# Adding the diagonal mask of the row maxima on VectorE instead of TensorE, in an attention kernel

## The chip, the cores and the metric

The kernel runs on one core of one Trainium2 chip. The metric is device time in microseconds (us), lower is better.

## The reference

One layer: x is normalised (`xn`), goes through an attention and a gated side branch, and the result is `x + s * g`. The change lies in the attention:

```python
# B = 2, S = 2048, HIDDEN = 1024, N_HEADS = 32, N_KV = 8, Q_PER_KV = 4, HEAD_DIM = 32
qkv = jnp.einsum('bsh,oh->bso', hidden_states, w_qkv) + b_qkv
...
q = _rope(q, cos, sin); k = _rope(k, cos, sin)
mask = _blocksparse_mask(S)   # blocks of 64: causal, and (i-j < 16 or (j+1) % 8 == 0)
scores = jnp.einsum('bqhd,bkhd->bhqk', q, k) * SM_SCALE
scores = jnp.where(mask[None, None], scores, jnp.finfo(scores.dtype).min)
probs = jax.nn.softmax(scores, axis=-1)
ctx = jnp.einsum('bhqk,bkhd->bqhd', probs, v).reshape(B, S, HIDDEN)
out = jnp.einsum('bsh,oh->bso', ctx, w_dense) + b_dense
```

## The kernel before, in words

There are three stages, one after the other: `project` (q, k, v and the normalised x), `attend` (the attention) and `finish` (output matrices, gate, result). In `attend` a *group* is one batch entry and one key head with its 4 query heads; there are 16 groups, and a loop of 8 passes (`STEPS2`) takes two in each pass.

For a stable softmax the kernel needs the maximum of each query row before it takes exponentials. So each score is computed twice. The first time the queries are on the partitions: TensorE (PE) writes a *bank* of up to 512 scores of a row into one of 3 PSUM buffers (`MAXB`, `max_bank`, L1407) and VectorE (DVE) takes the maximum along the row (`take`, L1312). `fold` (L1317) joins the pieces of a row, `max_row` (L1414) turns the maxima and `row` (L1324) puts them out for a DMA (L1158) that places them as an extra row of `q_stack`. The second time the keys are on the partitions and the maximum is already subtracted by that extra row (`scores`, L1428); ScalarE (ACT) takes the exponential (L1275). `products` (L1439) multiplies the probabilities with v, GpSimd (POOL) adds probabilities of several key blocks (L1232, L1236), and `sums` (L1463) sums them over the keys on PE.

A bank of the maxima covers 128 queries and a piece of their keys. Where that piece ends at the diagonal, keys later than the query must not count. Before the change PE adds a mask of -1e30 in the same PSUM bank by one further matmul, of an identity with `mask_q`, 128 columns for each head in the bank; the same is done with `mask_late` for the oldest block of the window. By `max_banks` one pass of the loop has 220 banks, of which 108 have the diagonal mask:

| masked banks in one pass | heads in the bank | columns of a head | masked tiles (heads x banks) |
|---|---|---|---|
| 80 | 1 | 512 | 80 |
| 16 | 1 | 384 | 16 |
| 8 | 2 | 256 | 16 |
| 4 | 4 | 128 | 16 |

That is 128 masked tiles in a pass. Ahead of the loop stands a *lead* of 57 banks of the first group, 30 of them masked (16 of one head with 512 columns, 8 of one head with 384, 4 of two heads, 2 of four), with 40 masked tiles.

PE takes banks, scores, products and sums in an order that `attention_order` writes out once, before the kernel is built. It walks through the work with modelled costs (`pe_time`, the `MAX_...` and `EXP_...` constants) and puts next what it reckons to be ready: a bank needs the buffer that was read three banks ago, a score one of 3 score buffers. All engines follow this order, and semaphores enforce what it supposes: `max_full` says that a bank is written, `max_read` that it has been read.

Of the kernel before, what the change touches and what calls it, by code (L numbers as in the profile page):

```python
# [5 lines left out]
ALU = mybir.AluOpType  # L6
# [3 lines left out]
BF16 = mybir.dt.bfloat16  # L10
# [3 lines left out]
P = 128  # L14
B, S, D = 2, 2048, 1024
KC = D // P
N_KV, QH, HD = 8, 4, 32
# [40 lines left out]
TO_NARROW, TO_WIDE = 95.0, 98.0  # L58
AFTER_PE, AFTER_OTHERS, SETTLE = 200.0, 130.0, 70.0
EXP_FIXED, EXP_COLUMN = 107.0, 0.844  # L60
MAX_FIXED, MAX_COLUMN = 68.0, 1.04
ADD_FIXED, ADD_COLUMN = 175.0, 8.52
COPY_OUT, TURN_DVE, SPLIT_POOL, PLACING = 540.0, 700.0, 1300.0, 4000.0

# [92 lines left out]
def bank_columns(bank):  # L157
    return len(bank["heads"]) * sum(w for _, w in bank["pieces"])
# [3 lines left out]
    return max(SHORTEST, columns * COLUMN + ISSUE)  # L162


def narrow_time(columns):

    return 2 * (2 * columns * COLUMN + 6) + 40


def pe_time(kind, item):  # L170
    if kind == "bank":
        masked = {None: 0, "diagonal": P * len(item["heads"]), "late queries": QH * BLK}[item["mask"]]
        return (sum(len(item["heads"]) * stream_time(w) for _, w in item["pieces"])
                + (stream_time(masked) if masked else 0))
    if kind == "scores":
        _, _, n, diagonal, far = item
        return stream_time(BLK * n) + (stream_time(P) if diagonal else 0) + (stream_time(BLK * far) if far else 0)
    if kind == "row":
        return 2 * (2 * P * COLUMN + 6)
    if kind == "values":  # L180
        return narrow_time(BLK * item[2])
    if kind == "sums":
        _, span, _, direct = item
        return sum(narrow_time(w) for w in ([span[1]] if span else []) + [w for _, _, w in direct])
    raise ValueError(kind)


def attention_order():
# [50 lines left out]
    while at < len(scores) or pos < len(stream) or values or sums or rows:  # L239
# [82 lines left out]
        elif kind == "bank":  # L322
            g, (_, m) = stream[pos]
            pos += 1
            pe += pe_time("bank", m)
            dve = max(dve, pe + AFTER_PE) + MAX_FIXED + MAX_COLUMN * bank_columns(m)
            read.append(dve + SETTLE)
            taken += bank_columns(m)
            order.append(("bank", g, m))
            if ending and ending[0][0] == "invert":  # L330
                _, s, c, piece = ending[0]
                if piece == 1 or totals[s, c] <= dve + 500:
                    order.append(ending.pop(0))
                    dve = max(dve, totals[s, c] + SETTLE) + TURN_DVE + (0 if piece == 0 else 450)
                    totals[s, c] = dve + SETTLE
            if ending and ending[0][0] == "split":
                _, s, c = ending[0]
                order.append(ending.pop(0))
                pool = max(pool, totals[s, c], contexts[s, c]) + SPLIT_POOL
                split_done = pool + SETTLE  # L340
        elif kind == "row":
            _, g, c = rows.pop(0)
            pe += pe_time("row", None)
            dve = max(dve, pe + AFTER_PE) + 200
            read.append(dve + SETTLE)
            order.append(("row", g, c))
            to_place.discard((g, c))
            placed[g, c] = dve + PLACING
        elif kind == "values":
            _, s, c, i, u = values.pop(0)  # L350
            n = unit_at[s, c, i]
            pe += pe_time("values", u)
            users[n] -= 1
            free[n] = max(free[n], pe + AFTER_PE)
            last = i == len(key_units(c)) - 1
            order.append(("values", s, c, i, u, last))
            if last:
                order.append(("context", s, c))
                act = max(act, pe + AFTER_PE, split_done) + COPY_OUT
                context_free = contexts[s, c] = act + SETTLE  # L360
        else:
            _, s, c, which, group = sums.pop(0)
            pe += pe_time("sums", group)
            if group[2]:
                add_free.append(pe + AFTER_PE)
            for m in {d[0] for d in group[3]}:
                n = unit_at[s, c, m]
                users[n] -= 1
                free[n] = max(free[n], pe + AFTER_PE)
            last = which == len(sum_groups(c)) - 1  # L370
            order.append(("sums", s, c, which, group, last))
            if last:
                order.append(("totals", s, c))
                act = max(act, pe + AFTER_PE, split_done) + COPY_OUT
                sum_free = totals[s, c] = act + SETTLE
                ending += [("invert", s, c, piece) for piece in range(2)] + [("split", s, c)]
# [670 lines left out]
def attend(nc, ctx_parts, q_stack, k_stack, v_slot, qk_loaded, load_group, load_first_weights,  # L1047
# [17 lines left out]
    with ExitStack() as ctx:  # L1065
# [6 lines left out]
        ones = sb("ones", [P, HD], F32)  # L1072
        partial = [sb(f"partial{i}", [P, NCH, 3, QH * (TG // P)], F32) for i in range(2)]
        top = [sb(f"top{i}", [P, NCH, QH * (TG // P)], F32) for i in range(2)]
        shift_row = [sb(f"shift_row{i}", [QH * (TG // P), P], F16) for i in range(2)]
        probs = [sb(f"probs{i}", [P, QH, TG], F32) for i in range(PROBRING)]
        added = [sb(f"added{i}", [P, QH, TG], F32) for i in range(ADDRING)]
# [9 lines left out]
        max_full = sem("max_full")  # L1087
        max_read = sem("max_read")
        folded = sem("folded")
        row_placed = [sem(f"row_placed{i}") for i in range(2)]  # L1090
        score_full = sem("score_full")
        prob_done = sem("prob_done")
# [203 lines left out]
        def _(dve):  # L1296
            for i in range(2):
                nc.vector.memset(partial[i][:, :, :, :], LOWEST).then_inc(set_up, 1)
            nc.vector.memset(ones[:, :], 1.0).then_inc(set_up, 1)
            dve.sem_inc(max_read, MAX0)  # L1300
            dve.wait_ge(set_up, 5)

            def take(r, k, bank, slot):

                t, c = bank["t"], bank["t"] // TILES
                heads = bank["heads"]
                w = sum(x for _, x in bank["pieces"])
                dve.wait_ge(max_full, r * BANKS + k + 1)

                dst = partial[slot][:, c, bank["seg"], heads[0] * TILES + t % TILES:heads[-1] * TILES + t % TILES + 1:TILES]  # L1310
                src = MAXB[k % MAXRING][:, 0:len(heads) * w].rearrange("p (h w) -> p h w", w=w)
                nc.vector.tensor_reduce(dst, src, AX.X, ALU.max).then_inc(max_read, 1)  # L1312

            def fold(r, k, c, slot):
# [57 lines left out]
        def _(pe):  # L1372
            pe.sem_inc(values_done, VAL0)
            pe.sem_inc(summed, SUM0)
            pe.wait_ge(set_up, 5)

            def wait_max_bank(r, k):

# [6 lines left out]
            def max_bank(r, k, bank, slot):  # L1385
# [11 lines left out]
                                    k_stack[slot][0:STACK, start:start + width]))  # L1397
                        at += width
                whole = dst[:, 0:len(bank["heads"]) * w].rearrange("p (h w) -> p h w", w=w)
                if bank["mask"] == "diagonal":  # L1400
                    mms.append((whole[:, :, w - P:w], ident_bf[:, :],
                                mask_q[:, :].unsqueeze(1).to_broadcast([P, len(bank["heads"]), P])))
                elif bank["mask"] == "late queries":
                    mms.append((whole[:, :, 0:BLK], ident_bf[:, :],
                                mask_late[:, :].unsqueeze(1).to_broadcast([P, QH, BLK])))
                for m, (o, a, b) in enumerate(mms):
# [727 lines left out]
```

## Time and profile before

| | |
|---|---|
| median of 3 runs | 3035.96 us (3034.25 to 3041.17) |
| the profiled execution | 3031.39 us, its span 3029.6 us |
| PE busy / DVE busy in the span | 93% / 71% |
| ACT busy / POOL busy in the span | 50% / 56% |
| `attend` | from about 655 to 2317 us of the span |

"Busy" of PE takes in the time in which a matmul is still on its way through the array, so that following matmuls overlap; the distance from start to start is what one of them costs. "PEld" is the loading of the stationary operand, beside the matmuls. What stands in brackets behind a row is the idle time of the engine before it, and what ended it. The granted clock is given as a share of full speed: 1.00 is 2.4 GHz and 0.50 is 1.2 GHz.

### The profile page before, as it was taken

Reading aid. Unit: us, or ns where it says so; the run is one execution under the profiler, and the core shown is the slowest. Engines: PE = TensorE matmul, PEld = TensorE weight load, DVE = VectorE, ACT = ScalarE, POOL = GpSimd, SP = SyncE. Lnnn points to the kernel's source line nnn. Section 1 sums busy time; section 2 is a strip of 40 time slices with the busy share of each in tenths; the row PEclk is TensorE's granted clock in tenths of the full one; section 3 lists DMA queues with packets and bytes.
Section 4 is the critical chain, followed back from the end, with each engine's and each line's share of the span. In section 5 each row is a group of like instructions: output and inputs, shape, how many; then the busy total and the mean of one; then the engine's idle time right before and its main releaser. Section 6 shows DMA issues by size and latency. Waiting matters only on the chain. (4 is left out here: it accounts for less than half of the span.)

```text
span 3029.6 us, 64976 instructions
## 1 busy us (share of the span) xinstructions
PE 2820.9 (93%) x20799; PEld 1340.0 (44%) x20799; DVE 2139.9 (71%) x3608; ACT 1502.2 (50%) x3242; POOL 1710.7 (56%) x698
## 2 busy tenths in 40 slices
PE   4999999959999999999999999999996999988888
PEld 2555555514444444444444444444443444433333
DVE  5878788767767767767677677676776786666564
ACT  3333333215666666666566666666664333333222
POOL 0333333317878878978788789787895222222222
PEclk9999999969999999999999999999998999999999
DMA  8444443334220221122112201220221333464454
GB/s 266 143 137 143 137 144 120 102 72 135 42 36 16 45 42 24 30 39 45 27 24 45 43 16 34 43 45 16 35 42 62 112 112 112 165 222 170 168 187 149
DMA packets 142842, 268.78 MB, mean 89 GB/s; under 512 B 17249, under 2 KB 58337, under 8 KB 140578
## 3 DMA queue, kind: packets, MB, share of 16 engines
q1 hardware_dynamic: 119458, 214.10, 25.9%
q10 hardware_dynamic: 23040, 50.34, 4.6%
q8 instruction: 185, 3.03, 0.4%
q14 instruction: 159, 1.30, 0.1%
HBM read 155.06 MB, written 109.05 MB: 87 GB/s over the span
## 5 line engine op out<-in xcount | busy, mean ns | idle before, releaser
L1312 DVE TENSOR_REDUCE partial<-bank 128x1 f32<-128x512 f32 (+4 forms) x1817 | 1101.9, 662 | 383.4 <-PE bank L1407 381.2
L1275 ACT ACTIVATE probs<-bank 128x512 f32<-128x512 f32 (+6 forms) x2368 | 995.8, 488 | 533.1 <-PE bank L1428 495.6
L1232 POOL TENSOR_TENSOR added<-probs 128x2048 f32<-128x2048 f32 (+3 forms) x176 | 606.5, 3450 | 255.7 <-ACT probs L1275 211.1
L1428 PE MATMUL bank<-q_stack,k_stack 97*128 97x512 f16 (+6 forms) x2368 | 706.0, 329 | 27.7 <-issue 21.3
L1407 PE MATMUL bank<-k_stack,q_stack 96*128 96x512 f16 (+4 forms) x2633 | 664.3, 316 | 36.2 <-DMA v_slot<-v_parts 33.7
L1236 POOL TENSOR_TENSOR added<-added,probs 128x2048 f32<-128x2048 f32 (+2 forms) x208 | 664.4, 3194 | 13.2
L2001 PE MATMUL bank<-w_first,mats 128*128 128x512 f16 x2496 | 572.0, 389 | 63.1 <-DVE p L1873 45.3
L1439 PE MATMUL bank<-probs,v_slot 128*32 128x512 f32 (+6 forms) x4736 | 467.9, 489 | 2.9 <-ACT probs L1275 2.9
L1723 POOL TENSOR_TENSOR result<-tile,shared 128x512 f32<-128x512 f32 x128 | 166.5, 1307 | 528.2 <-DVE tile L1869 291.7
L2001 PEld LDWEIGHTS bank<-w_first,mats 128*128 128x128 f16 x2496 | 246.5, 100 | 382.6 <-issue 57.4
L699 POOL TENSOR_TENSOR rotated<-by_cos,by_sin 128x512 f32<-128x512 f32 x80 | 137.1, 1714 | 436.6 <-DVE by_sin L941 436.6
L1428 PEld LDWEIGHTS bank<-q_stack,k_stack 97*128 97x128 f16 x2368 | 226.9, 98 | 301.6 <-ACT probs L1275 105.2
L1407 PEld LDWEIGHTS bank<-k_stack,q_stack 96*128 96x128 f16 x2633 | 211.4, 99 | 268.8 <-DVE partial L1312 104.9
L1023 PE MATMUL bank<-xt_hi,w_hi 128*128 128x512 f16 x640 | 244.2, 382 | 13.9 <-DVE natural_z L922 13.9
L1023 PE MATMUL bank<-xt_lo,w_hi 128*128 128x512 f16 x640 | 244.0, 381 | 0.0
L1023 PE MATMUL bank<-xt_hi,w_lo 128*128 128x512 f16 x640 | 243.7, 381 | 0.0
L1428 PE MATMUL bank<-mask_k,ident_bf 128*128 128x128 bf16 x1024 | 211.5, 224 | 0.0
L1407 PE MATMUL bank<-mask_q,ident_bf 128*128 128x128 bf16 (+2 forms) x894 | 209.6, 234 | 0.0
L1439 PEld LDWEIGHTS bank<-probs,v_slot 128*32 128x32 f32 x4736 | 111.3, 108 | 175.0 <-ACT probs L1275 92.1
L1873 DVE SCALAR_TENSOR_TENSOR tile<-bank,p 128x512 f32<-128x512 f32 x96 | 65.8, 688 | 146.4 <-PE bank L2008 82.1
L1463 PE MATMUL bank<-added,ones 128*32 128x512 f32 (+3 forms) x1408 | 149.1, 491 | 12.5 <-POOL added L1236 12.3
L796 ACT ACTIVATE raw<-bank,bqk 128x512 f32<-128x512 f32 x80 | 54.9, 686 | 206.8 <-PE bank L1023 197.7
(154 smaller groups left out, 2987.4 us busy)
## 6 DMA issues: line engine op xcount, KB each, us to landing
q_stack<-q_parts SPq DMA_DIRECT2D x102, 256.0 KB, 9.5
xin<-x ACTq DMA_DIRECT2D x32, 512.0 KB, 7.0
xt_parts<-xt_f SPq DMA_DIRECT2D x64, 256.0 KB, 2.1
ctx_parts<-scaled SPq DMA_DIRECT2D x64, 256.0 KB, 2.0
quarters<-ctx_parts SPq DMA_DIRECT2D x32, 512.0 KB, 3.8
dense_parts<-result ACTq DMA_DIRECT2D x64, 256.0 KB, 2.0
quarters<-xt_parts SPq DMA_DIRECT2D x32, 512.0 KB, 6.1
shared<-dense_parts SPq DMA_DIRECT2D x32, 512.0 KB, 4.9
```

Source lines behind the costliest of these rows:

```text
L699: nc.gpsimd.tensor_tensor(rotated[f % 2][:, :], by_cos[f % 2][:, :], by_sin[f % 2][:, :], ALU.add).then_inc(rotated_done, 1)
L1023: mm = nc.tensor.matmul(dst[:, 0:width], stay, move, start=(k == 0 and m == 0), stop=(k == KC - 1 and m == 2))
L1232: nc.gpsimd.tensor_tensor(dst, of(members[0]), of(m), ALU.add).then_inc(units_added, 1)
L1236: nc.gpsimd.tensor_tensor(dst, dst, of(m), ALU.add).then_inc(units_added, 1)
L1275: nc.scalar.activation(probs[PROB_SLOT[unit]][:, h, 0:BLK * n], SCOREB[SCORE_SLOT[k]][:, 0:BLK * n], ACT.Exp, scale=SM_SCALE).then_inc(pro ...
L1312: nc.vector.tensor_reduce(dst, src, AX.X, ALU.max).then_inc(max_read, 1)
L1407: last = nc.tensor.matmul(o, a, b, start=(m == 0), stop=(m == len(mms) - 1), skip_group_check=True)
L1428: last = nc.tensor.matmul(o, a, b, start=(m == 0), stop=(m == len(mms) - 1), skip_group_check=True)
L1439: last = nc.tensor.matmul(CTXB[h * HD:(h + 1) * HD, at:at + BLK * n], v_slot[s][:, j, :], probs[PROB_SLOT[unit]][:, h, 0:BLK * n], start=( ...
L1463: last = nc.tensor.matmul(SUMB[h * HD:(h + 1) * HD, start:start + width], ones[:, :], src[:, h, at:at + width], start=(n == 0 and x == 0), ...
L1723: nc.gpsimd.tensor_tensor(result[n][:, :], tile[n][:, :], add[:, col_of(n) * OUTW:(col_of(n) + 1) * OUTW], ALU.add).then_inc(result_done, 1)
L2001: mm = nc.tensor.matmul(bank[:, :], mats[g % 2][part][:, k, m, at * P:(at + 1) * P], weights_at[:, k, half, :], start=(start and k == 0 an ...
```

## The change

For a bank with the diagonal mask PE no longer issues the mask matmul. VectorE adds the mask and takes the maximum in one operation, `tensor_tensor_reduce`, which adds a second operand, writes the sum back to the PSUM bank and puts the maximum into `accum_out`. This operation gives one maximum, so a bank with several heads takes one operation for each head, where `tensor_reduce` took one for the whole bank. The mask is widened to 512 columns in SBUF (`mask_wide`: zeros, then `mask_q`), and a tile of `w` columns takes the last `w` of them. A semaphore `diagonals`, for which nobody waits, is incremented ahead of the operations of each such bank. Banks with `mask_late` stay as they are. The planner's costs follow: no mask time on PE, `MASK_FIXED` for each masked tile on DVE; so the written-out order can change too.

```diff
-MAX_FIXED, MAX_COLUMN = 68.0, 1.04
+MAX_FIXED, MAX_COLUMN, MASK_FIXED = 68.0, 1.04, 90.0
...
+def read_time(bank):
+    parts = len(bank["heads"]) if bank["mask"] == "diagonal" else 1
+    return parts * (MAX_FIXED + (MASK_FIXED if bank["mask"] == "diagonal" else 0)) + MAX_COLUMN * bank_columns(bank)
...
-        masked = {None: 0, "diagonal": P * len(item["heads"]), "late queries": QH * BLK}[item["mask"]]
+        masked = {None: 0, "diagonal": 0, "late queries": QH * BLK}[item["mask"]]
...
-            dve = max(dve, pe + AFTER_PE) + MAX_FIXED + MAX_COLUMN * bank_columns(m)
+            dve = max(dve, pe + AFTER_PE) + read_time(m)
...
+        mask_wide = sb("mask_wide", [P, PSUM_BANK], BF16)
...
+        diagonals = sem("diagonals")
...
+            nc.vector.memset(mask_wide[:, 0:PSUM_BANK - P], 0.0)
+            nc.vector.tensor_copy(mask_wide[:, PSUM_BANK - P:PSUM_BANK], mask_q[:, :]).then_inc(set_up, 1)
             dve.sem_inc(max_read, MAX0)
-            dve.wait_ge(set_up, 5)
+            dve.wait_ge(set_up, 6)
...
+                if bank["mask"] == "diagonal":
+                    dve.sem_inc(diagonals, 1)
+                    for i, h in enumerate(heads):
+                        col = h * TILES + t % TILES
+                        last = nc.vector.tensor_tensor_reduce(src[:, i, :], src[:, i, :], mask_wide[:, PSUM_BANK - w:PSUM_BANK],
+                                                              1.0, LOWEST, ALU.add, ALU.max,
+                                                              accum_out=partial[slot][:, c, bank["seg"], col:col + 1])
+                    last.then_inc(max_read, 1)
+                    return
                 nc.vector.tensor_reduce(dst, src, AX.X, ALU.max).then_inc(max_read, 1)
...
-            pe.wait_ge(set_up, 5)
+            pe.wait_ge(set_up, 6)
...
-                if bank["mask"] == "diagonal":
-                    mms.append((whole[:, :, w - P:w], ident_bf[:, :],
-                                mask_q[:, :].unsqueeze(1).to_broadcast([P, len(bank["heads"]), P])))
-                elif bank["mask"] == "late queries":
+                if bank["mask"] == "late queries":
```

## Rows read from the trace of the kernel before

**Rows 1.** The page: busy times, and the span in 40 slices.

```profile
span 3029.6 us, 64976 instructions
PE 2820.9 (93%) x20799; PEld 1340.0 (44%) x20799; DVE 2139.9 (71%) x3608; ACT 1502.2 (50%) x3242; POOL 1710.7 (56%) x698
...
PE   4999999959999999999999999999996999988888
```

**Rows 2.** Windows: one loop pass, ten us of the lead, and four dense stretches.

```profile
core 0: us, PE busy (x) PEld busy (x) DVE busy (x) ACT busy (x) POOL busy (x), PEclk, DMA share, GB/s
892.00:1096.00 204.00, 198.60 (x1848) 93.31 (x1848) 148.12 (x261) 133.28 (x313) 168.07 (x56) 0.98 0.19 34
665.00:675.00 10.00, 10.00 (x27) 2.31 (x26) 9.98 (x18) 0.00 (x0) 0.00 (x0) 0.50 0.01 2
912.00:922.00 10.00, 10.00 (x90) 4.93 (x90) 9.41 (x17) 7.39 (x17) 9.92 (x4) 1.00 0.09 30
962.00:972.00 10.00, 10.00 (x84) 4.05 (x83) 8.82 (x17) 7.60 (x16) 7.10 (x3) 1.00 0.01 2
1012.00:1022.00 10.00, 10.00 (x89) 4.82 (x92) 8.96 (x16) 7.14 (x17) 9.92 (x4) 1.00 0.21 77
1062.00:1072.00 10.00, 10.00 (x67) 3.64 (x66) 8.45 (x16) 6.34 (x14) 9.92 (x4) 1.00 0.01 2
```

**Rows 3.** Timeline of PE: first matmul of passes 2 and 8, last stall of pass 1.

```profile
888.29 1.08 PE L1463 MATMUL bank<-added,ones 128*32 128x256 f32 x8 [1.53 <-POOL added L1236]
892.24 0.61 PE L1428 MATMUL bank<-q_stack,k_stack 97*128 97x512 f16 x1 [2.44 <-issue]
2116.83 0.61 PE L1428 MATMUL bank<-q_stack,k_stack 97*128 97x512 f16 x1 [3.33 <-issue]
```

**Rows 4.** Timeline of PE inside a pass: banks and scores back to back.

```profile
1305.00 0.38 PE L1407 MATMUL bank<-k_stack,q_stack 96*128 96x512 f16 x1
1305.22 0.22 PE L1407 MATMUL bank<-mask_q,ident_bf 128*128 128x128 bf16 x1
1305.28 0.33 PE L1428 MATMUL bank<-q_stack,k_stack 97*128 97x384 f16 x1
```

**Rows 5.** Waits of PEld from 700 to 2296 us: total, times, longest.

```profile
PEld bank L1407 <- DVE partial L1312: 81.7, 165, 0.9
```

**Rows 6.** Groups of instructions by form: busy, mean ns; idle before, and its end.

```profile
L1407 PE MATMUL bank<-mask_q,ident_bf 128*128 128x128 bf16 x792 | 177.0, 223 | 0.0
L1312 DVE TENSOR_REDUCE partial<-bank 128x1 f32<-128x512 f32 x1449 | 916.6, 682 | 337.9 <-PE bank L1407 336.7
L1312 DVE TENSOR_REDUCE partial<-bank 128x4 f32<-128x256 f32 x66 | 27.3, 414 | 0.0
L847 DVE TENSOR_TENSOR xt_lo<-bank,xt_hi 128x512 f16<-128x512 f32 x64 | 43.5, 680 | 14.0 <-ACT xt_hi L745 13.9
L835 DVE MEMSET rstd<- 128x4 f32 x8 | 0.5, 62 | 0.0
L1880 DVE TENSOR_SCALAR shared<-shared 128x2 f32<-128x2 f32 x1 | 0.2, 170 | 0.0
```

**Rows 7.** Timeline of DVE: five reduces in a row.

```profile
1332.27 3.08 DVE L1312 TENSOR_REDUCE partial<-bank 128x1 f32<-128x512 f32 x5 [1.91 <-PE bank L1407]
```

**Rows 8.** Timeline of DVE and POOL in `project`, side by side.

```profile
300.00 1.76 POOL L699 TENSOR_TENSOR rotated<-by_cos,by_sin 128x512 f32<-128x512 f32 x1 [3.77 <-DVE by_sin L941]
300.56 1.75 DVE L949 SCALAR_TENSOR_TENSOR out_half<-stages,out_half 128x512 f16<-128x512 f32 x1
301.73 1.71 POOL L705 TENSOR_TENSOR stages<-stages 128x512 f32<-128x512 f32 x1
302.24 0.68 DVE L847 TENSOR_TENSOR xt_lo<-bank,xt_hi 128x512 f16<-128x512 f32 x1
```

**Rows 9.** One line's instructions: duration min/median/max, for L847 and L939.

```profile
L847 DVE TENSOR_TENSOR xt_lo<-bank,xt_hi x64: 676/678/692, 27.3 to 553.9; 128x512 f16<-128x512 f32 x64
L939 DVE TENSOR_TENSOR by_cos<-raw,table x80: 676/693/1781, 75.8 to 625.6; 128x512 f32<-128x512 f32 x80
L939 DVEq FUSED_REGOPS  x3: 57/65/65, 73.5 to 362.9; - x3
```

**Rows 10.** Timeline of DVE and waits of PE around the start of `attend`.

```profile
637.70 0.09 DVE L1299 MEMSET ones<- 128x32 f32 x1
...
PE bank L1407 <- DMA v_slot<-v_parts: 33.7, 1, 33.7
```

## The prediction

> **What bounds the kernel now.** I read the page first. PE is busy for 93% of the span and in nearly every slice of the attention for nine tenths or more; DVE has 71% [rows 1]. Only `attend` changes, so I then read one pass of its loop in the windows: in 204 us PE is busy 198.6, DVE 148.1, POOL 168.1 and ACT 133.3 [rows 2]. The passes are alike: the first score of pass 2 starts at 892.24 and that of pass 8 at 2116.83, which is six passes of 204.1 us [rows 3]. PE's visible idle time in a pass is little: 2.4 to 3.3 us at the turn of the loop and 1.5 us for POOL's last addition [rows 3]. A busy PE could still be slow, so I looked at the starts. Inside a pass a matmul of 512 columns starts at 1305.00, the mask matmul at 1305.22 and the next score at 1305.28 [rows 4]: each starts when the one before has sent its columns, at full clock, and nothing else decides. The 223 ns that the groups give for a mask matmul [rows 6] is its way through the array and not its price; its price is the distance to the next start. So PE's stream of columns bounds the passes, and DVE has 204.1 - 148.1 = 56 us of air in each.
>
> The lead is different. Between 665 and 675 us DVE is busy 9.98 of 10 us, with the clock of PE at 0.50, which is 1.2 GHz [rows 2]. There VectorE is the bound, and what is taken from PE is worth nothing.
>
> **PE: the mask matmul goes.** 512 columns take 0.22 us from start to start, so 128 take 0.055, and the mask row agrees (0.06, read to a hundredth) [rows 4]. In a pass there are 96 masked banks of one head, 8 of two and 4 of four: 96 x 0.055 + 8 x 0.11 + 4 x 0.22 = 7.1 us. Eight passes: -56.8 us. By the rounded 0.06 it would be 7.5 us a pass, -60. In the lead PE's saving is hidden behind DVE: 0. Its weight load (the identity) runs beside matmuls and goes with it; the next load has the bank's own matmul to hide behind, as other loads have now: 0.
>
> **DVE: a tensor_reduce becomes tensor_tensor_reduce.** The trace has no such operation, so I bound it. Five reduces of 512 columns in a row take 3.08 us, the last of them 0.68: (3.08 - 0.68) / 4 = 0.600 us from start to start [rows 6, 7]. The 256-column form is 267 ns shorter than the 512 one, 1.04 ns a column [rows 6], which leaves 600 - 512 x 1.04 = 68 ns fixed. The nearest row for the main part is L847, which reads a PSUM bank and an SBUF operand: 680 ns for 512 columns against 682 for the reduce [rows 6]. So streaming the mask costs nothing. What is new is the writing out of the maximum at the end of the operation. From below: nothing, since the present reduce writes its maximum too within its 682 ns. From above: a whole tiny operation and no overlap with what follows, 170 ns (L1880) and the 80 ns by which reduces overlap now (682 - 600), together 250 ns. Between these I take a tiny operation that overlaps like the others, 170 - 80 = 90 ns; the smallest operation of all, a memset of 62 ns [rows 6], says that it may be less. The Trainium skill (VectorE: DVE Perf Modes, section on two Vector instructions with no wait between them) says that an operation which also writes out its accumulator is two instructions, the main one and an accumulator read; no row here shows it, and the page has no duration for the second.
>
> Per pass: 128 masked tiles x 0.09 = 11.5 us, and 20 operations more for the banks with several heads (8 banks with one more, 4 with three more), 20 x 0.068 = 1.4 us. The Trainium skill (same page, section on the TRN2 errata) gives each VectorE operation that reads PSUM 120 cycles of 0.96 GHz, 125 ns, beyond its columns; by that the 20 would cost 2.5 us, 1.1 more a pass. DVE goes from 148.1 to 161.0 us in a pass that should shrink to about 197 to 198: 82% busy. It stays under PE, and the waits of PE for it are what it can cost. From 700 to 2296 us 165 loads of L1407 waited for a reduce [rows 5], some 20.6 in a pass, and 108 of 220 banks are masked: if every such wait behind a masked bank becomes 0.09 longer and none is absorbed, 20.6 x 0.49 x 0.09 = 0.9 us a pass, 7.3 in all. I take all of it. From below it is 0, if the new order has other work there.
>
> `sem_inc(diagonals)` is the sequencer's: the nearest row is 57 to 65 ns [rows 9]. It runs while DVE is still at the bank before, so 0; with that cover gone it is 108 x 0.06 = 6.5 us of DVE a pass, still 30 us under PE. Nobody waits for it.
>
> **The lead.** DVE is the bound, so its price is paid whole: 40 masked tiles x 0.09 = 3.6, and 10 operations more x 0.068 = 0.7: +4.3 us (0.7 to 10.7 by the bounds).
>
> **Set-up.** A memset and a copy behind the memset of `ones` at 637.70: under half a us, while PE then waits 33.7 us for a load by DMA [rows 10]. 0. The order changes because the planner's costs do. The same units of work are in it, and I count no gain or loss of it beyond the waits. Behind a longer masked read stand, on DVE, the fold, the inversions of the sums and the row for the placing DMA; these lie far from their users, and cost 0 while DVE has 36 us of air.
>
> **The sum.** 3031.4 (the profiled execution) - 56.8 + 7.3 + 4.3 = 2986.2. The median of the runs lies 4.6 above the profiled one, so the forecast for a median is 2990.8, say 2991 us.
>
> **Rivals.** *The operation is dear and DVE decides in dense stretches.* At 250 ns DVE has 148.1 + 32 + 1.4 = 181.5 us in a pass, 33.4 more, or 1.6 for each 10 us. The four densest stretches shown stand at 9.41, 8.96, 8.82 and 8.45 [rows 2]; 1.6 more makes them 2.2 us too full in all. The planner reckons 90 and can't route around it. With waits of 20.6 x 0.49 x 0.25 = 2.5, a pass loses 4.7, eight 38, the lead 10.7: 3031.4 - 56.8 + 38 + 10.7 = 3023, a median of 3028. For it: the operation is unseen. Against: two thirds of DVE's idle stays.
>
> *Slower than before: the write-back to PSUM halves the rate.* The new operation reads and writes the same bank, and no row shows DVE writing PSUM at all. If each masked column takes 1.04 ns more, a pass with 80 x 512 + 16 x 384 + 8 x 512 + 4 x 512 = 53,248 such columns has 161.0 + 55.4 = 216 us of DVE: the passes are 12.3 longer (98 us), the lead 14.9 + 4.3: 3031 + 98 + 19 = 3149, a median of 3153. It decides from (204.1 - 161.0) / 53,248 = 0.8 ns a column. Against it: operations that write SBUF run at the same 680 ns whatever they read.
>
> *VectorE and GpSimd get into each other's way.* POOL is busy 168 of 204 us. Beside POOL an operation with two SBUF operands took 1.75 us (L949, and up to 1781 ns for L939), but L847, with one operand in PSUM, took 0.68 beside POOL's L705 and never more than 692 ns [rows 8, 9]. The new operation is of L847's kind. If it did happen the time would be that of the rival before. I give both 0.09 together.
>
> *POOL takes part of it back.* POOL would be 168 / 198 = 85% busy, and PE already waits 1.5 us for its last addition [rows 3]. If half of the 7.1 us goes there: 3031.4 - 28.4 + 4.3 + 4.6 = 3012. If all of it goes, nothing changes.
>
> *The mask matmul was free.* Excluded by its starts [rows 4], unless PE's places are refilled with waits: then 3036, and 3040 with the lead's 4.3.
>
> **How the numbers follow.** Forecast 0.66, the dear operation 0.11, half given back to POOL 0.09, no change (all given back) 0.05, slower by PSUM or POOL's port 0.09. The range goes from 2974 (no price and no waits: 3031.4 - 56.8 = 2974.6) to 3022, which takes in the half given back and a price of some 200 ns; the forecast's own is 2974 to 3000. A measurement of this kernel can tell 0.2%, 6 us. Faster (below 3030): 0.66 + 0.09 + 0.07 of the dear case = 0.82. Same: 0.03 of the dear case and 0.05 = 0.08. Slower: 0.09 and 0.01 = 0.10.
>
> **What would show it.** L1407 rows of `mask_q` gone, and the next matmul 0.22 us behind a 512-column bank. Passes of 197 to 198 us. A DVE main part near 680 ns with something of 60 to 170 ns behind it, and 0.69 us from start to start. DVE near 161 us a pass; the lead longer by 4 us. Wrong it would be by a main part of over 1.1 us, by PEld waits for L1312's successor well over 100 us, by a longer stall for POOL at the end of a pass, or by a fall of the granted clock.

## The result, and the profile after

| | us |
|---|---|
| kernel before | 3037.15 median of 4 runs (3034.25 to 3041.17) |
| changed kernel | 3015.53 median of 4 runs (3012.98 to 3015.89) |
| ratio | 0.9926, 95% interval 0.9909 to 0.9943 |
| forecast | 2991, range 2974 to 3022 |

The kernel is faster by 0.7%, clear of the interval, and the time lies in the range, but the gain is 21.6 us where some 45 were forecast. The profiled execution took 3012.98 us. From the first matmul of `attend` to the first of `finish` it is 655.06 to 2300.76 us against 654.59 to 2323.09 before, 22.8 us shorter; `finish`, whose instructions are the same, took 710.4 us against 706.5, and in the other runs below 707.7 to 712.3. So that is scatter, and the question is why `attend` gave 22.8 and not 45.

The page of the changed kernel answers to [rows 1]:

```profile
span 3011.2 us, 65326 instructions
PE 2799.4 (93%) x19905; PEld 1258.8 (42%) x19905; DVE 2204.4 (73%) x4844; ACT 1500.0 (50%) x3242; POOL 1711.3 (57%) x698
```

894 matmuls and their loads are gone, and the busy time of DVE rose by 64.5 us. The windows of its pass 2 and of ten us of the lead answer to [rows 2]:

```profile
core 0: us, PE busy (x) PEld busy (x) DVE busy (x) ACT busy (x) POOL busy (x), PEclk, DMA share, GB/s
891.62:1092.17 200.55, 194.60 (x1740) 82.91 (x1741) 155.66 (x408) 132.84 (x313) 167.70 (x57) 0.99 0.20 35
665.00:675.00 10.00, 9.10 (x24) 2.00 (x22) 9.93 (x34) 0.00 (x0) 0.00 (x0) 0.50 0.00 1
```

DVE has 155.7 us in a pass, less than the 161.0 forecast, and 45 us of air are left. The lead is DVE's as before. From its first matmul to the first score of pass 1 it takes 35.99 us (655.06 to 691.05), against 34.04 before (654.59 to 688.63): 1.95 us more, where 4.3 were forecast. The timeline of PE, with the first matmul of passes 2 and 8 and the last stall of pass 7, answers to [rows 3]:

```profile
891.62 0.60 PE L1445 MATMUL bank<-q_stack,k_stack 97*128 97x512 f16 x1 [3.48 <-issue]
...
2091.97 0.64 PE L1480 MATMUL bank<-added,ones 128*32 128x256 f32 x8 [1.45 <-POOL added L1244]
2095.94 0.60 PE L1445 MATMUL bank<-q_stack,k_stack 97*128 97x512 f16 x1 [3.11 <-issue]
```

Six passes take 1204.3 us, 200.7 each against 204.1. A pass gained 3.4 us where 6.2 were forecast. The stalls between the passes are about the old ones.

What the new operation costs is read from the groups by form and from the timeline of DVE in the lead, where it has work all the time [rows 6, 7]:

```profile
L1327 DVE CUSTOM_DVE_ANT_0 bank<-bank,mask_wide 128x512 f32<-128x512 f32 x656 | 440.8, 712 | 79.7 <-PE bank L1424 77.4
L1327 DVE DVE_READ_ACCUMULATOR2_ANT partial<- 128x1 f32 x1064 | 150.0, 141 | 0.0
```

```profile
660.39 0.73 DVE L1327 CUSTOM_DVE_ANT_0 bank<-bank,mask_wide 128x512 f32<-128x512 f32 x1
661.04 0.14 DVE L1327 DVE_READ_ACCUMULATOR2_ANT partial<- 128x1 f32 x1
661.04 0.73 DVE L1327 CUSTOM_DVE_ANT_0 bank<-bank,mask_wide 128x512 f32<-128x512 f32 x1
661.69 0.14 DVE L1327 DVE_READ_ACCUMULATOR2_ANT partial<- 128x1 f32 x1
```

The operation is two instructions, as the Trainium skill has it (VectorE: DVE Perf Modes, section on two Vector instructions with no wait between them). But the accumulator read of 141 ns starts together with the next main part, and hides behind it. From start to start a masked tile takes 0.65 us against 0.60 for the reduce: its price is 0.05 us, not 0.09.

So both prices were no worse than forecast, PE's matmuls are gone, and still 2.8 us a pass are missing. The waits of PEld from 700 to 2296 us answer to [rows 5]:

```profile
PEld bank L1445 <- ACT probs L1283: 162.4, 392, 0.8
...
PEld bank L1424 <- DVE partial L1327: 98.2, 164, 1.0
...
PEld bank L1424 <- DVE partial L1332: 44.7, 119, 0.8
```

Loads of banks waited 142.9 us for VectorE, where it was 81.7. Such a wait is covered where a matmul is still on its way: the waits of PE itself, which count idle time alone, have no row for VectorE in this kernel (they stand below, behind the controls). So it isn't lost time by itself; but it says that PE now more often arrives before its partner.

The second thing that changed is the order. Counted in the orders that the planner writes, PE changes 103 times a pass between wide matmuls (banks, scores) and narrow ones (rows, products, sums) before, and 131 times after. What a change costs is seen in the timeline of PE in the kernel before:

```profile
1313.08 0.22 PE L1407 MATMUL bank<-mask_q,ident_bf 128*128 128x128 bf16 x1
1313.23 0.42 PE L1439 MATMUL bank<-probs,v_slot 128*32 128x128 f32 x8
```

The narrow matmul starts 0.15 us behind one of 128 columns, which would take 0.055: about 0.1 us for the change. 28 more of them are some 2.7 us a pass, by chance just what is missing. That was the first theory, and it fell.

### The profile page after: what moved, and what is told of

It is laid out like the page before. It is cut to its first block and busy times, and to the rows that moved or that the text cites. A ratio compares the mean times of both kernels' runs of the same rounds, so it can differ in the third digit from the quotient of the medians.

```text
span 3011.2 us, 65326 instructions
## 1 busy us (share of the span) xinstructions
PE 2799.4 (93%) x19905; PEld 1258.8 (42%) x19905; DVE 2204.4 (73%) x4844; ACT 1500.0 (50%) x3242; POOL 1711.3 (57%) x698
## 5 line engine op out<-in xcount | busy, mean ns | idle before, releaser
L1445 PE MATMUL bank<-q_stack,k_stack 97*128 97x512 f16 (+6 forms) x2368 | 696.4, 330 | 28.5 <-issue 21.8
L1332 DVE TENSOR_REDUCE partial<-bank 128x1 f32<-128x512 f32 (+2 forms) x923 | 576.0, 663 | 186.6 <-PE bank L1424 185.5
L1327 DVE CUSTOM_DVE_ANT_0 bank<-bank,mask_wide 128x512 f32<-128x512 f32 (+3 forms) x1064 | 601.3, 613 | 124.0 <-PE bank L1424 120.2
L1424 PE MATMUL bank<-k_stack,q_stack 96*128 96x512 f16 (+4 forms) x2633 | 641.1, 317 | 37.5 <-DMA v_slot<-v_parts 34.5
L1456 PE MATMUL bank<-probs,v_slot 128*32 128x512 f32 (+6 forms) x4736 | 487.6, 491 | 2.9 <-ACT probs L1283 2.9
L1424 PEld LDWEIGHTS bank<-k_stack,q_stack 96*128 96x128 f16 x2633 | 200.7, 99 | 321.7 <-DVE partial L1327 115.3
L1456 PEld LDWEIGHTS bank<-probs,v_slot 128*32 128x32 f32 x4736 | 99.4, 108 | 154.4 <-ACT probs L1283 100.8
```

What stands on the lines that cost most here:

```text
L1327: last = nc.vector.tensor_tensor_reduce(src[:, i, :], src[:, i, :], mask_wide[:, PSUM_BANK - w:PSUM_BANK], 1.0, LOWEST, ALU.add, ALU.max, ...
L1424: last = nc.tensor.matmul(o, a, b, start=(m == 0), stop=(m == len(mms) - 1), skip_group_check=True)
L1445: last = nc.tensor.matmul(o, a, b, start=(m == 0), stop=(m == len(mms) - 1), skip_group_check=True)
L1456: last = nc.tensor.matmul(CTXB[h * HD:(h + 1) * HD, at:at + BLK * n], v_slot[s][:, j, :], probs[PROB_SLOT[unit]][:, h, 0:BLK * n], start=( ...
```

## The experiments

All ratios are to runs of the kernel before on the same chip. "Pass" is the mean of six, from the first score of pass 2 to that of pass 8, as above. It is read from one profiled execution of each kernel, and such an execution lies up to 6.4 us from the median of its kernel (E12; that of E5 lies 6.2 below its own). So a difference of half a us a pass is not clear of scatter.

| run | operations | order | us | ratio (95%) | pass |
|---|---|---|---|---|---|
| before | mask on PE | old | 3033 to 3037 | 1 | 204.1 |
| changed | mask on DVE | new | 3015.5 | 0.9926 (0.9909 to 0.9943) | 200.7 |
| E1 | mask on DVE | old | 3033.4 | 1.0003 (0.9994 to 1.0012) | 203.6 |
| E2 | mask on PE | new | 3051.5 | 1.0065 (1.0051 to 1.0079) | 205.7 |
| E3 | mask on DVE | MASK_FIXED 50 | 3008.6 | 0.9913 (0.9900 to 0.9927) | 200.3 |
| E4 | no mask | old | 3006.8 | 0.9905 (0.9890 to 0.9920) | 200.1 |
| E5 | mask on DVE | tuned | 2997.1 | 0.9878 (0.9863 to 0.9893) | 198.3 |
| E6 | mask on PE | tuned | 3043.3 | 1.0029 (1.0019 to 1.0040) | 204.8 |
| E7 | no mask, DVE reads half | old | 2995.0 | 0.9869 (0.9851 to 0.9887) | 199.7 |
| E8 | mask on DVE and a filler | old | 3053.3 | 1.0063 (1.0048 to 1.0079) | 205.9 |
| E9 | no mask, POOL adds half | old | 2973.9 | 0.9807 (0.9792 to 0.9822) | 196.7 |
| E10 | no mask, ACT does half | old | 2986.5 | 0.9850 (0.9835 to 0.9865) | 198.3 |
| E11 | as E5, lead's masks on PE | tuned | 2993.1 | 0.9868 (0.9853 to 0.9883) | 198.4 |
| E12 | mask on DVE | banks ahead | 3021.1 | 0.9962 (0.9949 to 0.9976) | 202.5 |
| E13 | mask on PE, POOL adds half | old | 3023.2 | 0.9974 (0.9961 to 0.9986) | 203.0 |
| E14 | mask on PE, ACT does half | old | 3026.1 | 0.9976 (0.9965 to 0.9987) | 202.9 |
| E15 | mask on DVE, POOL adds half | new | 2998.0 | 0.9880 (0.9863 to 0.9896) | 198.8 |
| E16 | mask on DVE, ACT does half | new | 3005.0 | 0.9905 (0.9888 to 0.9921) | 199.7 |

**E1: the new operations in the old order.**

```diff
-        masked = {None: 0, "diagonal": 0, "late queries": QH * BLK}[item["mask"]]
+        masked = {None: 0, "diagonal": P * len(item["heads"]), "late queries": QH * BLK}[item["mask"]]
...
-            dve = max(dve, pe + AFTER_PE) + read_time(m)
+            dve = max(dve, pe + AFTER_PE) + MAX_FIXED + MAX_COLUMN * bank_columns(m)
```

> The changed kernel with the order of the kernel before: only the two cost functions of the planner are as before, so the written-out order is that of before, entry for entry. Theory 'order': the changed kernel lost about 3.7 us a pass because its own order switches PE between the wide matmuls (banks, scores) and the narrow ones (rows, products, sums) 131 times in a pass instead of 103, at some 0.095 us each (1313.08 to 1313.23 in the trace of before, less 0.055 for the mask's columns). Then this kernel has passes of 197 to 198 us and a time of 2990 to 2998 us. Rival 'longer reads': PE waits for the longer reads of VectorE; with an order not made for them it waits more, so 3015 us or more, passes of 200.7 us or more.

3033.4 us, a ratio of 1.0003: with the order held, the change is worth nothing, as the rival "longer reads" had it. The theory of the switches is refuted, since 28 fewer of them didn't help. For these operations the new order does no damage: without it there is no gain. The windows of its pass 2 and its waits of PEld from 900 to 2100 us (for the kernel before the one row there is 60.9 us, below):

```profile
894.06:1097.63 203.57, 195.88 (x1741) 86.61 (x1741) 154.40 (x408) 132.40 (x313) 167.47 (x57) 0.98 0.19 34
```

```profile
PEld bank L1424 <- DVE partial L1327: 97.3, 253, 1.0
...
PEld bank L1424 <- DVE partial L1332: 38.0, 106, 0.8
```

And the kernel before in the same stretch:

```profile
PEld bank L1407 <- DVE partial L1312: 60.9, 123, 0.9
```

Waits of a bank for its buffer went from 123 to 359, from 60.9 to 135.3 us.

**E2: the old operations in the new order.** The same two cost functions, carried into the kernel before.

> The kernel before (mask matmul on PE, tensor_reduce on VectorE) with the order of the changed kernel. Theory 'order': 28 switches more a pass at 0.095 us are 2.7 us, and some more waits: passes of 206.5 to 208 us, 3055 to 3068 us. Rival 'longer reads': the order costs nothing by itself, so within 5 us of 3037.

3051.5 us, 18 slower; a pass is 1.6 longer. The new order doesn't suit the old operations, and a pass grows by less than the 2.7 us of 28 switches at 0.1. Why is not shown: from 900 to 2100 us loads waited longer than before, 82.5 us against 60.9 for VectorE (banks) and 165.0 against 145.7 for ACT. Neither theory had its number.

**E3: the measured price in the planner.**

```diff
-MAX_FIXED, MAX_COLUMN, MASK_FIXED = 68.0, 1.04, 90.0
+MAX_FIXED, MAX_COLUMN, MASK_FIXED = 68.0, 1.04, 50.0
```

> The changed kernel with the planner's MASK_FIXED at 50 ns, which is what the trace after shows (0.650 us from start to start against 0.600). The order changes again, with 129 switches a pass. Theory 'order' (switches count): about the same as the changed kernel, 3010 to 3016. Rival 'wrong cost': the planner's 90 ns is what spoils the order; with the right cost 2990 to 3000.

3008.6 us, between the two expectations. Its interval overlaps that of the changed kernel, and a pass is only 0.4 us shorter: the wrong cost in the planner isn't where most of the time went.

**E4: no diagonal mask at all, old order.** The kernel before without the mask matmul; the maxima cover later keys too.

```diff
-                if bank["mask"] == "diagonal":
-                    mms.append((whole[:, :, w - P:w], ident_bf[:, :],
-                                mask_q[:, :].unsqueeze(1).to_broadcast([P, len(bank["heads"]), P])))
-                elif bank["mask"] == "late queries":
+                if bank["mask"] == "late queries":
```

> The kernel before, in its own order, with the diagonal mask of the row maxima left out: no mask matmul on PE, and the plain tensor_reduce on VectorE, so the maxima also cover later keys. It shows what PE's side is worth by itself. By the price of 0.055 us for 128 columns: 7.1 us a pass, passes of 197.0 us, 2976 to 2984 us in all. If the mask matmuls were filled with waits, less than half of that: above 3008. The distance to the changed operations in the same order is the price of VectorE's side: 5 to 10 us by the theory 'order', over 30 by 'longer reads'.

3006.8 us, again between the two expectations, and passes of 200.1: even with nothing added on VectorE, 4.0 of the 7.1 us come out. 3.1 us of a pass are lost before VectorE's price is paid. This is the run on which the prediction's main step falls. E1 is 3.4 us a pass above it, for 154.4 - 147.7 = 6.7 us more of DVE's work in it:

```profile
891.06:1091.41 200.35, 192.61 (x1741) 86.45 (x1741) 147.72 (x260) 131.43 (x313) 167.72 (x57) 0.98 0.20 35
```

Half of what VectorE got came out as PE's time, though VectorE is idle for 49 us in each pass of E1. The waits of loads of banks for VectorE in E4, from 900 to 2100 us, lie between those of the kernel before (123) and of E1 (359):

```profile
PEld bank L1404 <- DVE partial L1312: 80.9, 195, 1.1
```

**E8: a filler on VectorE.** E1 with one more memset ahead of the reads of each masked bank. The wait in front of it is for a read four banks back.

```diff
                     dve.sem_inc(diagonals, 1)
+                    if not isinstance(r, int) or k >= 4:
+                        dve.wait_ge(max_read, MAX0 + r * BANKS + k - 3)
+                    nc.vector.memset(filler[k % 4][:, :], 0.0)
```

> The changed operations in the order of before, with one more small operation on VectorE, a memset of 128 x 64, ahead of the reads of each masked bank (108 in a pass; about 0.1 us each, some 10 us of VectorE a pass, by the 85 ns of the 128 x 32 memset in the trace of before). It measures how much of VectorE's added time comes out as PE's. Theory 'the masked banks stand where VectorE sets the pace': about half or more of it, passes 5 us or more longer than 203.6, 3070 us or more. Rival 'VectorE has air in each pass (some 48 us) and hides it': under 3045 us.

3053.3 us, between the two expectations. The windows of its pass 2:

```profile
894.46:1100.30 205.84, 196.92 (x1740) 86.71 (x1740) 159.78 (x516) 132.58 (x313) 167.75 (x56) 0.98 0.19 34
```

DVE has 5.4 us more than in E1, and not the 10 that the expectation reckoned with, since the memsets overlap with their neighbours: in the lead, where VectorE is the bound, 30 of them add 1.64 us (37.63 against 35.99), 0.055 each. A pass is 2.3 longer, 0.43 of it, where E1 against E4 gave 3.4 / 6.7 = 0.51. With 46 us of air in the pass, close to half of every us added at the masked banks is paid.

**E7, E9, E10: who takes PE's 3.1 us in E4?** Each is E4 with one partner relieved. In E7 VectorE reads the first half of each formerly masked tile. In E9 GpSimd adds only the first half of each addition. In E10 ACT takes the exponential of only the first half of each tile of scores. In E9 and E10 the other halves hold values set beforehand or left from earlier tiles; the memsets for it, ahead of the loop, are not shown in the diffs. E7:

```diff
+                if bank["mask"] == "diagonal":
+                    src = src[:, :, 0:w // 2]
                 nc.vector.tensor_reduce(dst, src, AX.X, ALU.max).then_inc(max_read, 1)
```

E9, then E10:

```diff
                 m, start, width = steps[j]
+                width = width // 2
...
-                        nc.scalar.activation(probs[PROB_SLOT[unit]][:, h, 0:BLK * n], SCOREB[SCORE_SLOT[k]][:, 0:BLK * n],
+                        nc.scalar.activation(probs[PROB_SLOT[unit]][:, h, 0:BLK * n // 2], SCOREB[SCORE_SLOT[k]][:, 0:BLK * n // 2],
```

> As the run with no mask in the order of before, and VectorE takes the maximum of only the first half of each formerly masked tile, so that 88 tile-banks of a pass are up to 0.27 us shorter; half of the columns of these banks are left out of the maxima. It tells who made PE wait when PE's masks were gone (a pass of 200.1 us, where 197.0 was due). If VectorE: the 3 us come back, passes of 197 to 198, 2980 to 2990 us. If ACT (the score buffers) or POOL holds PE: as before, 3003 to 3010 us.

> As the run with no mask in the order of before, and GpSimd adds only the first half of the columns of each addition (half of the probabilities are left out of the sums; the other half of the buffer holds ones). Halving the reads of VectorE left the passes at 199.7 us against 200.1 with no mask and 197.0 due by the columns. If GpSimd's additions hold PE (two more stalls of 0.7 us a pass stand in that trace than in the one of before), the passes fall to 198 or below, the time by 15 us or more to below 2992 us. If ACT holds PE, they stay at 199.5 or more.

> As the run with no mask in the order of before, and ACT takes the exponential of only the first half of each tile of scores (the other half of the probabilities is left out and holds earlier values), so that each score buffer is free some 0.2 us earlier. If the score buffers hold PE: passes of 198.5 us or below. If only GpSimd does: within 0.5 of 200.1 us.

E7: 2995.0 us, between its expectations, but its passes are 199.7, only 0.4 below E4, though DVE has 24 us less to do in each:

```profile
884.25:1083.39 199.14, 191.28 (x1740) 85.64 (x1741) 123.79 (x260) 131.26 (x314) 167.75 (x57) 0.98 0.20 35
```

So in the passes VectorE is not what holds PE in E4. What its whole time gains beyond them is in part the lead, where VectorE is the bound: 28.6 us (653.16 to 681.75) against 33.0 in E4 (656.79 to 689.79), 4.4 shorter. That its `attend` also starts 3.6 us earlier is scatter of the stage ahead. E9: 2973.9 us and passes of 196.7. GpSimd's relief doesn't act through VectorE, which is busy 147.6 us in pass 2 of E9 and 147.7 in that of E4. E10: 2986.5 us and passes of 198.3. Both are what the expectations gave for "it holds PE", but the same relief may help the kernel before too, so they need controls.

**E13, E14: the controls.** The same two edits in the kernel before.

> The control for the run with no mask and half of GpSimd's additions (passes of 196.7 us): the kernel before, masks on PE, with the same half of each addition left out. If GpSimd is what swallowed PE's saving in the old order, this kernel only loses the 1.5 us stall at the end of each pass (202.4 to 203 us) and the masks are worth 6 us or more between the two. If the relief speeds both up alike, its passes are about 200.7 us and the masks are worth 4 us with GpSimd relieved too.

> The control for the run with no mask and half of ACT's exponentials (198.3 us): the kernel before with the same half left out. If ACT holds PE only when the masks are gone: 203.5 us or more, masks worth 5 us or more. If alike: about 202.3 us, masks worth 4.

With GpSimd relieved on both sides the masks are worth 203.0 - 196.7 = 6.3 us a pass, nearly the 7.1 of their columns, and 3023.2 - 2973.9 = 49 us of the whole. That is what the expectation of E13 gave for "GpSimd is what swallowed PE's saving". With ACT relieved on both sides they are worth 202.87 - 198.33 = 4.5, between the expectations of E14. With neither, 4.0. So of the 3.1 us that don't come out in E4, GpSimd's additions take 2.3. ACT takes 0.5, which is no more than the scatter of a pass; by the ratios of the whole times (0.9976 and 0.9850, against 1 and 0.9905) the masks are worth 38 us with ACT relieved and 29 without, about 1.2 a pass more. So ACT's part is small and its size open. The two were never relieved together, so that their parts add up isn't shown either. The waits of PE itself say where, first in the kernel before, from 700 to 2290 us, then in E4 in the same stretch, then in E9 up to 2260 us:

```profile
PE bank L1463 <- POOL added L1236: 10.7, 7, 1.5
PE bank L1428 <- ACT probs L1275: 3.3, 8, 0.4
```

```profile
PE bank L1460 <- POOL added L1236: 17.7, 16, 1.5
PE bank L1460 <- POOL added L1232: 7.0, 16, 0.5
PE bank L1425 <- ACT probs L1275: 6.7, 16, 0.5
```

```profile
PE bank L1428 <- ACT probs L1276: 6.7, 16, 0.5
PE bank L1463 <- POOL added L1237: 3.7, 8, 0.5
```

Idle time of PE for GpSimd rose from 10.7 to 24.7 us with the masks gone, in stalls that weren't there before, and fell to 3.7 with half of the additions. In the kernel before with half of the additions (E13) it is 3.2. This stall of E4 has no counterpart in the kernel before:

```profile
1040.66 1.06 PE L1460 MATMUL bank<-added,ones 128*32 128x512 f32 x8 [0.69 <-POOL added L1236]
```

These stalls belong to E4, where PE has no mask and VectorE nothing more. With VectorE's longer reads (E1) they are nearly gone again: one stall a pass is left, and eight short ones of 1.8 us together. The same view of E1, then of the changed kernel:

```profile
PE bank L1480 <- POOL added L1244: 10.7, 7, 1.5
PE bank L1424 <- DVE partial L1327: 8.6, 29, 0.4
PE bank L1445 <- ACT probs L1283: 6.7, 16, 0.5
```

```profile
PE bank L1480 <- POOL added L1244: 11.8, 15, 1.5
PE bank L1445 <- ACT probs L1283: 4.8, 24, 0.2
```

In the old order VectorE takes GpSimd's place as the one that PE waits for. In the new order no wait of PE itself is for VectorE, and loads of banks waited for it 107.1 us from 900 to 2100 us, against 135.3 in E1.

**E15, E16: the same relief in the changed kernel, in its own order.**

> The changed kernel in its own order (200.7 us a pass) with half of each addition of GpSimd left out. If GpSimd holds PE there as in the old order with no mask: 197.5 us or below. If the new order got round it: 199 us or more, only the 1.4 us stall at the end of the pass gone.

> The changed kernel in its own order with the exponential of only the first half of each tile of scores. Loads of scores waited 162 us for ACT there, against 104 in the kernel before. If ACT is what holds PE in the new order: 198.5 us or below. If not: 200 us or more.

GpSimd's relief gives 200.7 - 198.8 = 1.9 us a pass, where it gives the kernel before 204.1 - 203.0 = 1.1: GpSimd takes 0.8 of the change's saving there, not 2.3. E15 and E16 both stand between their two expectations. ACT's relief gives 1.0, and gives the kernel before 1.2: in the new order ACT takes nothing more than it did, as far as a pass can tell. So GpSimd and ACT hold back less of the saving in the changed kernel than in E4. What they hold in E1 (the same operations as the changed kernel, in the old order) wasn't run.

**E5, E6, E12: other orders.** E5 has the new operations, E6 the old ones, both with orders found by moving the balance between banks and scores and the moment at which they count as ready; E12 pushes the banks ahead instead. No engine's instructions differ, only their order.

```diff
-        now = {kind for kind, ready in options.items() if ready <= pe}
+        now = {kind for kind, ready in options.items() if ready <= pe + (20 if kind in ("bank", "scores") else 0)}
...
-        late = at == len(scores) or taken * span < n_scores * total
+        late = at == len(scores) or taken * span < (n_scores - 4000) * total
```

(E5; E6 has 100 ns for banks, 20 for scores and - 2250; E12 has + 1000 and no ns. E5 and E12 have MASK_FIXED 50.)

> The changed kernel with another written-out order: MASK_FIXED at 50, banks held back by 4,000 columns against the scores (late compares with n_scores - 4000), and banks and scores counted as ready 20 ns early. Same operations; 118 switches between wide and narrow matmuls in a pass, where the changed kernel has 131 and the run with MASK_FIXED 50 has 129. Theory 'the order decides how much of PE's saving is kept': 10 switches fewer at 0.1 us and fewer waits, passes of 197 to 198.5 us (200.3 with MASK_FIXED 50), 2985 to 2998 us in all. Rival 'VectorE's reads hold PE whatever the order': 3005 to 3012, as with MASK_FIXED 50.

> The kernel before (mask on PE) with an order found in the same way: banks held back by 2,250 columns, banks counted as ready 100 ns and scores 20 ns early. It asks whether a better order alone is worth as much as the change. Theory 'both': the order gives the old operations some 1 us a pass, 3022 to 3030 us, and the new operations stay ahead by 20 us and more when both have a good order. Rival 'it is all order': within 10 us of the new operations with their tuned order.

> The changed operations with a third order: MASK_FIXED 50 and banks pushed ahead by 1,000 columns (n_scores + 1000). The operations are the same; 125 switches a pass against 129 with MASK_FIXED 50 alone. Theory 'how well the order fits decides, not the number of switches': the planner's own end of a pass is 3.3 us later than that with MASK_FIXED 50, so passes of 202 to 204.5 us and 3022 to 3040 us, with all or most of the change's gain gone. Rival 'the number of switches decides': 0.4 us a pass less, 3003 to 3008 us.

E5: 2997.1 us, 18 us faster than the changed kernel with the same work, and with E11 the fastest of the kernels that leave no work out. E12: 3021.1 us, just below its range. Three orders of the same operations span 3021 to 2997 us, as much as the change itself brought; with the old order (E1, 3033) it is 36 us. They have 125, 129 and 118 switches (E12, E3, E5): E12 has fewer than E3 and is 12 us slower, so the number of switches doesn't decide. E6: 3043.3 us, 8 slower than before and slower than expected, with 93 switches, the fewest of all. So it isn't shown what the best order of the old operations would give; one order tuned for them was run, and it was slower, where the one tuned for the new operations was faster.

**E11: the lead.** E5 with the masks of the lead on PE (`isinstance(r, int)` chooses).

> The new operations in the tuned order, but in the lead ahead of the loop the masks stay on PE. VectorE sets the lead's pace: 40 masked tiles x 0.05 and 10 operations x 0.068 are 2.7 us. PE sends there at 1.2 GHz, 0.43 us for 512 columns and 0.11 for the mask, under VectorE's 0.60. So the lead is 2 to 3 us shorter, the passes stay at 198.3, 2994 us. If PE at its lower clock becomes the lead's bound, no gain.

2993.1 us against 2997.1 with overlapping intervals, so the whole time can't tell. The traces can: from the first matmul of `attend` to the first score the lead takes 34.04 us (659.23 to 693.27) in E11 and 36.00 (653.39 to 689.39) in E5. It is 2.0 us shorter, the low end of what was expected, and as long as in the kernel before.

## Why the prediction was wrong

**The step that failed** is in the part on what bounds the kernel: "each starts when the one before has sent its columns, at full clock, and nothing else decides. [...] So PE's stream of columns bounds the passes". It was read from 0.3 us of one pass [rows 4] and from PE's busy time, which hides short waits: a bank's matmul is shown busy for 0.38 us, where the next could start after 0.22. In fact PE runs close behind its partners in parts of each pass. Taking 7.1 us of columns from PE gives 4.0 (E4), and 6.3 only where POOL is relieved on both sides (E13 against E9).

**The waits for VectorE** were forecast at 0.9 us a pass, as one price for each wait seen in the trace. That was mis-sized, and its reason was wrong: the waits are not a fixed set. From 900 to 2100 us 123 loads of banks waited for VectorE before, 195 with the masks gone from PE (E4) and 359 with VectorE's longer reads too (E1). Of VectorE's added time 0.43 (E8) to 0.51 (E1 against E4) is paid, 3.4 us a pass in the old order. "It stays under PE" was said of averages, and holds of them.

**The order** was forecast at no gain and no loss. It is worth 203.55 - 200.72 = 2.8 us a pass, 18 us in all: without it the change brings nothing (E1). Step by step a pass goes from 204.1, less 7.1 (columns), plus 3.1 (not given back by PE's partners, E4, most of it by POOL), plus 3.4 (VectorE's longer reads, E1), less 2.8 (new order), to 200.7. Each term is the step from one run to the next, and not who holds PE in the changed kernel.

**Right or better than forecast:** the mask matmul's price, of which 6.3 us a pass show once GpSimd is out of the way (E13 against E9). The sum printed as 7.1 is 7.04 by its own terms, 0.5 us too much in eight passes. The new operation takes 0.65 us for 512 columns against 0.60 for the plain maximum, so streaming the mask and writing PSUM cost next to nothing and the slower rival fell; it doesn't clash with GpSimd (712 ns mean beside a POOL that is busy 84% of the pass); its price was 0.05, within 0 to 0.25 us. The lead grew by 1.95 us and not by 4.3. From start to start 512 columns take 0.65 us and 128 take 0.25 (656.31 to 656.56 in the timeline), which leaves 0.11 beyond 1.05 ns a column; the plain maximum has 0.068 [rows 6, 7]. The Trainium skill (VectorE: DVE Perf Modes, section on the TRN2 errata) gives 120 cycles of 0.96 GHz, 125 ns, beyond the columns to an operation from PSUM to SBUF. The plain maximum is one, and its measured 0.068 us is about half of that; the new operation writes PSUM, for which that table has no row, and has 0.11. The granted clock in a pass was 0.99, against 0.98 before. The rival "POOL takes part of it back" had 0.09 and the time 3012, next to the measured 3015.5; its mechanism is shown at work in E4 (E9, E13), but in the changed kernel GpSimd takes 0.8 us of a pass (E15) and not half of the 7.1. That the time agrees is luck.

**Open:** whom the new order's 2.8 us a pass come from. PE's own waits for VectorE, 8.6 us in E1, are gone in it, but they make only 1.1 us a pass. Of the 3.0 us between pass 2 of E1 and that of the changed kernel 1.7 are idle time of PE (203.57 - 195.88 against 200.55 - 194.60), and 1.3 lie within its busy time, though the matmuls are the same. E1 with GpSimd or ACT relieved would tell their part, and wasn't run.

## What to carry to other kernels

Where four engines run a written-out order and are busy 65 to 97% of it, as here, the busiest is not "the bound" by itself: before pricing what is taken from it, look at how near behind it the others run, stretch by stretch. Here 4.0 of 7.1 us came out, and that only while no other engine got more to do. Busy time and one back-to-back stretch don't show it; a run that leaves the work out (E4) does, and one with a partner relieved names who holds the rest, if the kernel before gets the same relief (E13). And judge a change of an operation with the order held and with the order redone: here they gave 0 and 22 us, and the next order 18 us more.

## What the runs showed of the hardware

VectorE's add-and-maximum on a PSUM bank, written back in place, takes 0.65 us from start to start for 512 columns, beside 0.60 of a plain maximum: the added operand and writing PSUM cost at most 0.05 us. Its accumulator read is a row of 141 ns that starts together with the next operation and ends before it. In this case a sum over the rows' durations (712 + 141 ns) overstates the operation by 0.2 us.
